# The route of the second scan stage cut in two pieces and moved to other ticks

## The chip, the cores and the metric

The kernel runs on one core of a Trainium2 chip. The metric is the device time of one execution in microseconds. Five engines run their own instruction streams beside one another and wait on semaphores: TensorE (PE in the profile, its weight loads PEld), VectorE (DVE), ScalarE (ACT), GpSimd (POOL) and SyncE (SP), which issues most DMAs. Indirect DMAs, which gather or scatter rows by a list of indices, are issued by GpSimd.

## The reference

Eight blocks are added to a residual of 4 x 1024 tokens with 256 features. The change is in the fifth, a state-space scan with a mixture of experts behind it:

```python
delta = softplus(x @ W_delta + b_delta); Bm = x @ W_B; Cm = x @ W_C      # 16 states
A = -exp(A_log)
def step(h, inp):
    bar_A = exp(minimum(d_t[..., None] * A, 10.0))
    bar_B = clip(d_t[..., None] * B_t[:, None, :], -10.0, 10.0)
    h = clip(bar_A * h + bar_B * x_t[..., None], -10000.0, 10000.0)
    y_t = sum(h * C_t[:, None, :], axis=-1) + x_t * D_param
...
probs = softmax(flat @ W_router); w2, idx2 = top_k(probs, 2)             # 4 experts
w2 = w2 / (sum(w2) + 1e-09)
moe = w2[:, 0, None] * all_out[idx2[:, 0], tok] + w2[:, 1, None] * all_out[idx2[:, 1], tok]
```

The kernel does not run every expert on every token. It sorts the scan's output rows by expert (two rows a token), and the experts run over tiles of 128 sorted rows.

## The kernel before, in words

The stage is `ssm1_stage`; its loops are those of the class `Scan`. The 4096 tokens are 8 chunks of 512, called chunk 0 to 7 here; a chunk is four tiles of 128 tokens. The scan of a chunk has 16 units, one for each state. In a unit GpSimd multiplies dt*u by B's row (the feed, L435, into a ring of six tiles `s_h`, three units ahead of the unit at hand), ScalarE makes two decays (L402), VectorE scans both halves of the 256 features (L370) and multiplies by C's row, in even units one half and in odd units both (L377), GpSimd the other half of an even unit (L444). TensorE adds the units up into y (L477), two units behind the others; a feed waits until the sum of the unit six before it has freed its tile. Chunks with an odd number go on from the state that the chunk before has left.

Beside the units run four "sides", generators that yield a tick and then issue some instructions. A chunk has 32 ticks, two to a unit. `Scan.program` puts an engine's sides into its queue at their ticks, in a fixed order at one tick: what is behind the scan (`back` of the chunk before), then `front` of the next chunk, then `early` of the one after. Every engine has one queue, in the order of the program text, so an instruction that waits holds up all behind it, the units too.

- `early(c)`: weights of the pair sums (ScalarE, L1015), the pair sums (TensorE, L1027), their addition to the residual and the norm's statistics (VectorE, L2350, L221), the norm's factors (GpSimd, L233 to L244), the normed rows (ScalarE, L2432), and eight gathers for the next chunk (GpSimd, L1005).
- `front(c)`: transposes (TensorE), xT, B and C, delta, softplus (ScalarE, L2452 to L2456), dt (VectorE, L2364), dt*u (GpSimd, L2509), its sums (ScalarE, L2462), three maxima (VectorE, L2360, L2367, L2370), their product and maximum (TensorE L2570, VectorE L2374), and from that the flag whether a clip can occur (GpSimd, up to L2520). VectorE reads the flag at the first unit of the chunk.
- `back(c)`: y is copied by ScalarE at tick 3 (L2473; only then can TensorE begin the next chunk's sums with the skip products, L472), turned, copied to the rows, and multiplied by the router's weights (L2595); ScalarE copies the logits (L2480).

`Ranks` makes the route of a part of the chunks. `vector_route` has 17 small operations that choose two experts for each token, then, with TensorE's product of the mask in between (`tensor_route`), 19 that give each row its place and norm the two weights. Each waits for the one before. Then `gpsimd_route` scatters the rows, two DMAs a tile (L1237). The parts are chunks 0 to 2, 3 to 5, 6, and 7. The first two are routed and scattered beside chunks 4 and 7: choice from tick 0 on, two operations a tick, places from tick 16, scatters from tick 21 (`TICKS`, `TICKS_G`, `TICKS_T`). After the scan all engines meet (`meet_all`), the parts 6 and 7 follow in `last_ranks`, a table of the tiles is made (L2253 to L2266), the weights of the experts are loaded and folded (L2643), and once all scatters have landed GpSimd gathers the rows for the experts (L2126).

Of the kernel before, what the change touches and what calls it, by code (L numbers as in the profile page):

```python
# [1074 lines left out]
class Ranks:  # L1075
# [50 lines left out]
    def vector_route(self, c, bank, normalise=False):  # L1126
        K, V, E, then = self.K, self.K.V, self.E, self.then
        i, n, tiles = self.part(c)
        e, size = V.e, self.sizes[i]
        p, a, b = (t[:, 0:n, :] for t in (self.p[i % 2], self.a, self.b))  # L1130
        oh = [t[:, 0:n, :] for t in self.oh]
        red, fl = self.red[:, 0:n], self.fl[:, 0:n]
# [29 lines left out]
        if self.capped:  # L1162
            then(e.tensor_tensor(b, oh[0], oh[1], ALU.add))
            yield 6
            e.scalar_tensor_tensor(mask, p, 0.0, b, ALU.is_gt, ALU.mult).then_inc(*self.masked.up())
        else:
            e.tensor_tensor(mask, oh[0], oh[1], ALU.add).then_inc(*self.masked.up())
        yield 7
# [60 lines left out]
    def gpsimd_route(self, c, bank, to=None, slots=SLOTS):  # L1229
        G, K = self.K.G, self.K  # L1230
        i, _, tiles = self.part(c)
        for t in range(tiles.start, tiles.stop):
            yield 7
            G.wait_ge(*self.routed.at(i))
            r = t // TPC % self.ring
            for j in range(2):
                G.e.indirect_dma_start(  # L1237
                    K.sorted_in if to is None else to,
                    bass.IndirectOffsetOnAxis(ap=self.where[j][:, t:t + 1], axis=0),
# [1040 lines left out]
def ssm1_stage(K, W):  # L2280
# [7 lines left out]
    ranks = Ranks(K, M0, E, (3, 3, 1, 1), T_ALL, [y_rows[:, chunk_tiles(c), :] for c in range(NC)], where, False)  # L2288
# [31 lines left out]
    def ranked_before(c):  # L2320
        return c - 1 if 0 < c < NC - 1 and ranks.part(c - 1) is not None else None
# [9 lines left out]
    def vector():  # L2331
# [13 lines left out]
        def early(c):  # L2345
            x4 = X[:, chunk_tiles(c), :]
            yield 10
# [3 lines left out]
            yield 11  # L2351
            V.wait_ge(*added.at(c))
            yield from ln.vector_stats(c, x4, 11)

        def front(c):
            r = c % 2
            yield 18
# [3 lines left out]
            yield 24  # L2361
# [3 lines left out]
            yield 25  # L2365
            V.wait_ge(*dt_made.at(c))
            V.e.tensor_reduce(stat[:, 0:1], dt[r][:], AX.XY, ALU.max).then_inc(*step.up())  # L2367
            yield 28
            V.wait_ge(*summed_up.at(c))
            V.e.tensor_reduce(stat[:, 1:2], sums[:], AX.X, ALU.max).then_inc(*bounded.up())  # L2370
            yield 30
# [39 lines left out]
        def back(c):  # L2411
            if ranked_before(c) is not None:
                yield from at_ticks(ranks.vector_route(c - 1, look, True), TICKS)

        sc.vector(None, clipped, early=early, front=front, back=back)

    def scalar():
# [7 lines left out]
        def early(c):  # L2425
            yield 0
            pairs.scalar_weights(c)
            yield 18
            S.wait_ge(*ln.made.at(c))
            S.wait_ge(*turned.at(c - 1))  # L2430
            for t in range(TPC):
                made = S.e.activation(xn[:, t, :], X[:, TPC * c + t, :], ACT.Identity,  # L2432
                                      bias=ln.addend[:, 0, t:t + 1], scale=ln.factor[:, 0, t:t + 1])
                yield 19 + t
            made.then_inc(*ln.used.up())

        def front(c):
            r = c % 2
            yield 13
# [4 lines left out]
            yield 15  # L2444
# [4 lines left out]
            yield 20  # L2449
# [7 lines left out]
            yield 27  # L2457
# [7 lines left out]
        def back(c):  # L2465
            rank = ranked_before(c)
# [1169 lines left out]
```

## Time and profile before

| what | us |
|---|---|
| median of 3 runs | 5479.54 (5471.48 to 5489.3) |
| the profiled execution | 5477.34 |
| its span in the profile | 5474.9 |
| busy: PE, DVE, POOL, ACT | 4027.3, 2888.8, 2526.4, 2220.8 |
| the scan of this stage, first scan of chunk 0 to last of chunk 7 | 2494.5 to 3091.4 |
| first gather of the expert rows | 3147.18 |

Starts and ends in the profile are counted in microseconds from the start of the span. An engine is busy while one of its instructions runs; an instruction that waits for a semaphore is not counted, one that is stopped on its way by another engine is. Square brackets behind an instruction tell how long its engine stood idle before it and which instruction released it. The durations of matmuls are modelled, and those of GpSimd are rough. "x2" in a row of the timeline means that two instructions were merged.

### The profile page before, as it was taken

How to read it: one execution, taken by the hardware profiler on the slowest of the kernel's cores; microseconds unless marked ns; L12 is line 12 of the kernel's file. 1: busy time of each engine (PE TensorE's matmuls, PEld its weight loads, DVE VectorE, ACT ScalarE, POOL GpSimd, SP SyncE). 2: the span in 40 equal slices, each digit the busy share in tenths (PEclk: the TensorE clock that was granted, in tenths of full speed). 3: DMA queues.
4: the chain of work that ended last, by engine and by line, in shares of the span. 5: the costliest groups of instructions: out<-in, count | busy, mean ns of one | idle time of the engine just before them, and what ended most of it. 6: DMA issues, size and time to landing. Idle time of an engine off the chain costs nothing.

```text
span 5474.9 us, 49155 instructions
## 1 busy us (share of the span) xinstructions
PE 4027.3 (74%) x14618; PEld 2263.6 (41%) x14620; DVE 2888.8 (53%) x5797; ACT 2220.8 (41%) x4003; POOL 2526.4 (46%) x2140
## 2 busy tenths in 40 slices
PE   6887888659757787986767499937936777778872
PEld 2333333347524455762323256534712222233562
DVE  6988999721156552117878622263244545455422
ACT  5565655211166652114545133321424444454141
POOL 5888999630133431017878622265051323132414
PEclk9999999779878888998878699959957777788896
DMA  6777655312200102224444411132442322211144
GB/s 177 201 202 198 178 145 145 110 63 100 69 16 16 31 23 71 86 65 133 134 118 134 131 45 46 42 111 80 135 108 46 60 36 44 36 36 34 67 128 133
DMA packets 382864, 510.64 MB, mean 93 GB/s; under 512 B 39945, under 2 KB 237102, under 8 KB 382526
## 3 DMA queue, kind: packets, MB, share of 16 engines
q1 hardware_dynamic: 337076, 410.50, 27.5%
q0 software_dynamic: 33984, 86.32, 5.3%
q10 hardware_dynamic: 11520, 10.49, 0.5%
q8 instruction: 123, 2.02, 0.2%
q14 instruction: 161, 1.32, 0.1%
HBM read 375.42 MB, written 138.28 MB: 94 GB/s over the span
## 4 chain that ended last, share of the span: by engine, by line
PE 32%; POOL 10%; DVE 8%; issue 7%; ACT 5%; DMA 4%; SPq 1%; POOLq 0%; DVEq 0%; ACTq 0%
PE s_gate_up L2148 7%; PE s_result_sum L2164 3%; PE s_hidden_sum L1570 3%; PE s_result_sum L1581 3%; PE s_out_sum L3463 2%; PE s_scores_T L3450 2%; POOL sorted_rows L943 2%; POOL s_gathered L963 2%; PE s_scores L3414 2%; POOL s_h L435 1%; DVE s_decay L370 1%; ACT s_weights_T L3269 1%; DMA s_rows<-sorted_rows 1%; DMA parts_of_max<-s_max_parts 1%; PE s_transposed L2138 1%
## 5 line engine op out<-in xcount | busy, mean ns | idle before, releaser
L477 PE MATMUL s_y_sum<-s_h,identity 128*128 128x512 f32 x1536 | 804.5, 662 | 239.8 <-POOL s_h L444 207.0
L435 POOL TENSOR_TENSOR s_h<-s_dtu,s_bc 128x1024 f32<-128x1024 f32 x384 | 904.4, 2368 | 102.5 <-PE s_y_sum L477 49.1
L402 ACT ACTIVATE s_decay<-s_dt,s_A 128x512 f32<-128x512 f32 x768 | 498.4, 682 | 391.7 <-DVE s_h L377 385.2
L477 PEld LDWEIGHTS s_y_sum<-s_h,identity 128*128 128x128 f32 x1536 | 304.1, 209 | 695.8 <-issue 320.3
L3269 ACT ACTIVATE s_weights_T<-s_scores_T 128x1024 f32<-128x1024 f32 (+3 forms) x384 | 300.3, 812 | 401.2 <-PE s_scores_T L3450 399.6
L2148 PE MATMUL s_gate_up<-s_w_gate_up,s_rowsT 128*128 x1184 | 423.8, 490 | 16.8 <-issue 16.5
L3333 POOL TENSOR_SCALAR_AFFINE_SELECT s_weights_T<-s_weights_T 128x256 f32<-128x256 f32 x256 | 104.3, 410 | 624.8 <-ACT s_weights_T L3269 622.7
L963 POOL DMA_INDIRECT s_gathered<-sorted_results,pick_row x192 | 199.9, 1041 | 410.6 <-SPq L113 339.8
L2207 DVE TENSOR_TENSOR s_mid<-s_act,s_gate_up 128x128 f32<-128x128 f32 (+1 forms) x228 | 92.7, 407 | 531.5 <-ACT s_act L2180 531.5
L370 DVE TENSOR_TENSOR_SCAN s_decay<-s_decay,s_carry,s_h 128x512 f32<-128x512 f32 x256 | 323.2, 1277 | 45.7 <-POOL s_clip_flag L2520 22.2
L444 POOL TENSOR_TENSOR s_h<-s_h,s_bc 128x512 f32<-128x512 f32 x256 | 328.1, 1282 | 37.7 <-DVE s_h L370 20.6
L377 DVE TENSOR_TENSOR s_h<-s_decay,s_bc 128x512 f32<-128x512 f32 x512 | 331.5, 667 | 0.0
L370 DVE TENSOR_TENSOR_SCAN s_decay<-s_decay,s_h 128x512 f32<-128x512 f32 x256 | 308.2, 1218 | 42.3 <-ACT s_decay L402 21.7
L1570 PE MATMUL s_hidden_sum<-s_rowsT,s_w_inter 128*128 128x320 f32 x1024 | 282.2, 437 | 0.9 <-ACT s_rowsT L1526 0.9
L1581 PE MATMUL s_result_sum<-s_w_exp_out,s_hidden 128*128 128x256 f32 x1280 | 279.1, 379 | 1.1 <-issue 1.1
L2148 PEld LDWEIGHTS s_gate_up<-s_w_gate_up,s_rowsT 128*128 128x128 f32 x1184 | 209.9, 192 | 141.1 <-issue 131.0
L3414 PE MATMUL s_scores<-s_keys,s_queries 96*128 96x512 bf16 (+3 forms) x550 | 194.5, 393 | 96.7 <-DVE s_maxima L3114 23.4
L3111 DVE CUSTOM_DVE_ANT_0 s_scores<-s_scores,s_mask_add 128x256 f32<-128x256 f32 (+2 forms) x380 | 189.3, 509 | 132.8 <-PE s_scores L3414 123.2
L3450 PE MATMUL s_scores_T<-s_queries,s_keys 99*128 99x512 bf16 (+3 forms) x768 | 216.7, 371 | 54.8 <-DMA s_queries<-parts_of_max 37.6
L1581 PEld LDWEIGHTS s_result_sum<-s_w_exp_out,s_hidden 128*128 128x128 f32 x1280 | 241.9, 190 | 34.3 <-issue 2.1
L1535 ACT ACTIVATE s_hidden<-s_hidden_sum 128x320 f32<-128x320 f32 x128 | 56.0, 437 | 467.5 <-PE s_hidden_sum L1570 467.5
L3114 DVE TENSOR_REDUCE s_maxima<-s_scores 128x1 f32<-128x512 f32 x170 | 117.3, 690 | 231.8 <-PE s_scores L3414 230.1
(523 smaller groups left out, 7975.8 us busy)
## 6 DMA issues: line engine op xcount, KB each, us to landing
s_bc<-s_bc_rows SPq DMA_DIRECT2D x384, 512.0 KB, 5.2
sorted_results<-s_result SPq DMA_DIRECT2D x228, 128.0 KB, 1.7
s_rows<-sorted_rows SPq DMA_DIRECT2D x160, 128.0 KB, 2.2
rows_by_expert<-zeros SPq DMA_DIRECT2D x16, 1024.0 KB
s_w_inter<-in_L_ffn_experts_inter SPq DMA_DIRECT2D x16, 1024.0 KB, 5.2
s_w_exp_out<-in_L_ffn_experts_out SPq DMA_DIRECT2D x16, 1024.0 KB, 8.8
s_queries<-parts_of_q SPq DMA_DIRECT2D x96, 128.0 KB, 4.5
s_keys<-parts_of_k SPq DMA_DIRECT2D x96, 128.0 KB, 7.6
```

The lines of the kernel that those rows point to most:

```text
L370: V.e.tensor_tensor_scan(decay if d < k else self.h[r][:, d, :], decay, self.h[r][:, d, :], self.carry[:, i, d:d + 1] if c % CPB else 0.0, ...
L377: V.e.tensor_tensor(self.h[r][:, d, :], self.decay[:, (2 * g + d) % 4, :], self.bc[r][:, 1, :], ALU.mult).then_inc(*(self.weighed_v if d = ...
L402: S.e.activation(self.decay[:, (2 * g + d) % 4, :], dt[q // self.passes % 2][:, at, :], ACT.Exp, scale=A[:, at, g % ns:g % ns + 1]).then_i ...
L435: G.e.tensor_tensor(self.h[r][:], dtu[q // self.passes % 2][:, at:at + 2, :], mid(self.bc[r][:, 0, :], 2), ALU.mult).then_inc(*self.fed.up())
L444: G.e.tensor_tensor(h, h, self.bc[g % self.RING][:, 1, :], ALU.mult).then_inc(*self.weighed_g.up())
L477: made = T.e.matmul(self.y[:, d, :], ident[:], self.h[r][:, d, :], start=False, stop=g % ns == ns - 1)
L963: G.e.indirect_dma_start(self.got[s][i][:], None, K.sorted_out, bass.IndirectOffsetOnAxis(ap=K.pick_row[i][:, t:t + 1], axis=0), bounds_ch ...
L1570: made = T.e.matmul(hb[half][:, 0:HALF], w_in[r][:, k, i * P:(i + 1) * P], xsT[r][:, k, half * HALF:(half + 1) * HALF], start=k == 0, stop ...
L1581: made = T.e.matmul(ob[n % 2][:, 0:D], hT[:, i, t * P:(t + 1) * P], w_out[r][:, i, :], start=i == 0, stop=i == KI - 1)
L2148: made = T.e.matmul(self.gb[j % 2][:, at:at + n], self.xT[j % 2][:, k, :], self.gu_flat[:, bass.ds(expert[j] * (DT * 2 * F) + (k * 2 * F + ...
L3269: S.e.activation(PT[n % 2][:, 2 * pair:2 * pair + 2, o:CH], st[pair][:, :, o:CH], ACT.Exp, scale=HD ** -0.5).then_inc(*weighed.up())
L3450: made = T.e.matmul(st[pair][:, i, o:CH], KS[u % 2][:, h, kt * P:(kt + 1) * P], QS[u % 2][:, h, qh * CH + o:(qh + 1) * CH], start=True, st ...
```

## The change

`vector_route` is cut in two generators. `vector_choose` makes the choice, up to the mask, and `vector_place` the places and the normed weights. The parts are now chunks 0 and 1, 2 and 3, 4 and 5, 6, and 7. The choice of a part runs beside the chunk that follows its last one, in ticks 21 to 31, as soon as the logits are there; its places beside the chunk after that, from tick 7 on at 0.6 tick an operation. So beside chunks 2, 4, 6 and 7 there is a choice, beside 3, 5 and 7 places. GpSimd scatters tile 0 beside chunk 3, tiles 1 to 4 beside chunk 4, 5 to 7 beside chunk 5, 8 to 11 beside chunk 6 and 12 to 15 beside chunk 7, a tile every seven ticks; the other 16 tiles follow after the engines have met, with the places of chunk 6, the choice and the places of chunk 7.

All other sides get new ticks. The front begins at tick 2 (before, 11) and ends with the flag at tick 24.5 (before, 31). The norm's side moves from ticks 6 to 18 to ticks 24 to 31. The turned y and the logits move from ticks 25 to 30 to ticks 16 to 20.5. The copy of y stays at tick 3, the gathers begin at tick 1 instead of 2.

```diff
     def vector_route(self, c, bank, normalise=False):
+        yield from self.vector_choose(c)
+        yield from self.vector_place(c, bank, normalise)
+
+    def vector_choose(self, c):
...
-    def gpsimd_route(self, c, bank, to=None, slots=SLOTS):
...
+    def gpsimd_scatter(self, tiles, to, slots):
+        G = self.K.G
+        for t in tiles:
             yield 7
-            G.wait_ge(*self.routed.at(i))
+            G.wait_ge(*self.routed.at(self.part_of[t // TPC]))
...
-    ranks = Ranks(K, M0, E, (3, 3, 1, 1), T_ALL, ...)
+    ranks = Ranks(K, M0, E, (2, 2, 2, 1, 1), T_ALL, ...)
...
-    TICKS = {5: (0, 0.5), 6: (2, 0.5), 7: (16, 0.5)}
-    TICKS_G, TICKS_T = {7: (21, 1)}, {6: (14.5, 0)}
+    TICKS = {5: (21, 1), 6: (23.5, 0.5), 7: (7, 0.6)}
+    SCATTERED = {2: range(1), 3: range(1, 5), 4: range(5, 8), 5: range(8, 12), 6: range(12, 16)}
+    IN_SCAN = 16
...
         def back(c):
-            if ranked_before(c) is not None:
-                yield from at_ticks(ranks.vector_route(c - 1, look, True), TICKS)
+            if c < NC - 1:
+                yield from merged(*[at_ticks(ranks.vector_place(c - 1, look, True), TICKS)] if ranked(c - 1) else [],
+                                  *[at_ticks(ranks.vector_choose(c), TICKS)] if ranked(c) else [])
...
         def back(c):
-            if ranked_before(c) is not None:
-                yield from at_ticks(ranks.gpsimd_route(c - 1, None, K.ssm_rows, E * T_ALL), TICKS_G)
+            tiles = SCATTERED.get(c, ())
+            if tiles:
+                yield from at_ticks(ranks.gpsimd_scatter(tiles, K.ssm_rows, E * T_ALL), {7: (25 if c == 2 else 3, 7)})
...
+        work = {"V": lambda: (ranks.vector_place(c - 1, lambda k: places[0], True), ranks.vector_choose(c),
+                              ranks.vector_place(c, lambda k: places[1], True)),
+                "S": lambda: (ranks.scalar_route(c, None),),
+                "G": lambda: (ranks.gpsimd_scatter(range(IN_SCAN, NT), K.ssm_rows, E * T_ALL),),
...
```

The ticks (`yield` lines) of the sides, before and after; the first `back` in the diff is VectorE's, the second GpSimd's:

| engine | side | before | after |
|---|---|---|---|
| VectorE | early | 10, 11 | 26, 26.5 |
| VectorE | front | 18, 24, 25, 28, 30 | 10, 13.5, 15, 20.5, 23 |
| ScalarE | early | 0, 18 | 13, 31 |
| ScalarE | front | 13, 15, 20, 27 | 4, 6.5, 9.5, 18 |
| ScalarE | back | 3, 27, 30 | 3, 17.5, 20.5 |
| GpSimd | early | gathers 2, 9, 16, 23; factors 16 | gathers 1, 8, 15, 22; factors 30 |
| GpSimd | front | 25, 31 | 15, 24.5 |
| TensorE | early | 6 | 24 |
| TensorE | front | 11, 14, 17, 29 | 2, 5, 8, 21.5 |
| TensorE | back | ranks 14.5; 25, 29 | ranks 5.5; 16, 19 |

## Rows read from the trace of the kernel before

**Rows 1.** Windows, one for each chunk: length, busy time (instructions) of engines, clock, DMA.

```profile
2494.51:2562.46 67.95, 49.28 (x110) 20.12 (x110) 56.62 (x71) 37.60 (x79) 64.93 (x46) 0.85 0.45 136
2562.46:2633.44 70.98, 50.97 (x133) 24.47 (x134) 58.57 (x70) 34.88 (x57) 60.23 (x44) 0.83 0.46 132
2633.44:2703.22 69.78, 53.85 (x142) 25.91 (x141) 56.73 (x71) 39.75 (x84) 61.01 (x44) 0.88 0.50 139
2703.22:2773.76 70.54, 52.11 (x137) 24.78 (x136) 58.56 (x71) 34.91 (x57) 60.41 (x44) 0.85 0.54 134
2773.76:2891.27 117.51, 64.42 (x146) 30.03 (x144) 82.21 (x106) 40.37 (x85) 82.70 (x66) 0.75 0.38 111
2891.27:2956.70 65.43, 49.02 (x131) 24.02 (x132) 58.59 (x70) 34.56 (x57) 53.76 (x38) 0.82 0.44 126
2956.70:3016.68 59.98, 49.17 (x126) 22.25 (x125) 53.84 (x61) 35.61 (x72) 51.74 (x32) 0.89 0.51 143
3016.68:3091.40 74.72, 36.92 (x70) 14.69 (x68) 70.83 (x92) 20.52 (x33) 47.90 (x30) 0.76 0.35 95
```

The engines' order in these rows is PE, PEld, DVE, ACT, POOL; the DMA's share and GB/s come last.

**Rows 2.** Waits of the stage: who waited <- for whom: us, times, longest.

```profile
DVE s_stat L2370 <- ACT s_softplus L2462: 36.6, 8, 12.3
...
DVE s_decay L370 <- POOL s_clip_flag L2520: 22.2, 3, 16.2
```

**Rows 3.** Timeline of POOL in chunk 2: start, us, instruction, [idle before <- releaser].

```profile
2685.70 1.00 POOL L1005 DMA_INDIRECT s_pair<-sorted_results,pick_row  x1 [0.30 <-issue]
```

**Rows 4.** Timeline of POOL in chunk 4, the first scatter.

```profile
2840.78 1.05 POOL L1237 DMA_INDIRECT rows_by_expert<-s_y_rows,s_row_of  x1 [10.09 <-DVE s_row_of L1206]
```

**Rows 5.** Timeline of DVE in chunk 2, the first scan of unit 4.

```profile
2645.97 1.22 DVE L370 TENSOR_TENSOR_SCAN s_decay<-s_decay,s_h 128x512 f32<-128x512 f32 x1
```

**Rows 6.** Timeline of DVE in chunk 4: first scans of units 5, 8 and 13, one operation.

```profile
2805.01 1.22 DVE L370 TENSOR_TENSOR_SCAN s_decay<-s_decay,s_h 128x512 f32<-128x512 f32 x1
...
2817.43 1.19 DVE L370 TENSOR_TENSOR_SCAN s_decay<-s_decay,s_h 128x512 f32<-128x512 f32 x1
...
2822.66 5.77 DVE L1184 TENSOR_TENSOR s_count_before<-s_cumulated,s_totals 128x4 f32<-128x4 f32 x1
...
2848.68 2.33 DVE L370 TENSOR_TENSOR_SCAN s_decay<-s_decay,s_h 128x512 f32<-128x512 f32 x2
```

**Rows 7.** Timeline of DVE in chunk 7: first scans of units 5, 8 and 13.

```profile
3042.86 2.45 DVE L370 TENSOR_TENSOR_SCAN s_decay<-s_decay,s_carry,s_h 128x512 f32<-128x512 f32 x2
...
3052.91 1.27 DVE L370 TENSOR_TENSOR_SCAN s_decay<-s_decay,s_carry,s_h 128x512 f32<-128x512 f32 x1
...
3080.38 2.47 DVE L370 TENSOR_TENSOR_SCAN s_decay<-s_decay,s_carry,s_h 128x512 f32<-128x512 f32 x2 [0.25 <-DVE pick_weight L1219]
```

**Rows 8.** Groups of the stage: count | busy us, mean ns | idle before, releasers.

```profile
L435 POOL TENSOR_TENSOR s_h<-s_dtu,s_bc 128x1024 f32<-128x1024 f32 x128 | 299.8, 2355 | 39.4 <-PE s_y_sum L477 39.0
L477 PE MATMUL s_y_sum<-s_h,identity 128*128 128x512 f32 x512 | 276.3, 681 | 115.1 <-POOL s_h L444 90.7 <-DVE s_h L377 24.2
```

**Rows 9.** Timeline of PE in chunk 2: skip products, and B and C.

```profile
2642.65 3.43 PE L472 MATMUL s_y_sum<-s_xT,s_skip_diagonals 128*128 128x512 f32 x4 [6.55 <-ACT s_y L2473]
...
2661.70 1.90 PE L2554 MATMUL s_front<-s_xT,s_w_bc 128*32 128x512 f32 x4 [0.39 <-ACT s_xT L2443]
```

**Rows 10.** Timelines of POOL and DVE behind the scan.

```profile
3101.40 1.29 POOL L444 TENSOR_TENSOR s_h<-s_h,s_bc 128x512 f32<-128x512 f32 x1
...
3112.83 0.17 DVE L1136 TENSOR_REDUCE s_route_red<-s_probs 128x4 f32<-128x16 f32 x1 [21.45 <-SPq L113]
...
3120.61 0.97 POOL L1237 DMA_INDIRECT rows_by_expert<-s_y_rows,s_row_of  x1 [10.34 <-DVE s_row_of L1206]
...
3136.04 5.03 POOL L1237 DMA_INDIRECT rows_by_expert<-s_y_rows,s_row_of  x1 [0.30 <-issue]
...
3147.18 1.06 POOL L2126 DMA_INDIRECT s_rows<-rows_by_expert,s_rows_at  x1 [2.27 <-DMA rows_by_expert<-s_y_rows,s_row_of]
```

**Rows 11.** Timeline of PE ahead of the scan: the second chunk's pair sums.

```profile
2458.89 6.55 PE L1027 MATMUL s_front<-s_pair,s_pair_weights 128*128 128x256 f32 x16 [9.74 <-ACT s_pair_weights L1015]
```

More of the change, by code:

```diff
@@ L1167, in vector_route, with vector_place @@
             e.tensor_tensor(mask, oh[0], oh[1], ALU.add).then_inc(*self.masked.up())
+    def vector_place(self, c, bank, normalise=False):
+        K, V, E, then = self.K, self.K.V, self.E, self.then
+        i, n, tiles = self.part(c)
+        e, size = V.e, self.sizes[i]
+        p, a, b = (t[:, 0:n, :] for t in (self.p[i % 2], self.a, self.b))
+        oh = [t[:, 0:n, :] for t in self.oh]
+        red, fl = self.red[:, 0:n], self.fl[:, 0:n]
+        weight = [w[:, tiles] for w in K.pick_weight]
         yield 7
@@ L2287, in ssm1_stage @@
     where = [M0.sb(f"row_of{i}", [P, NT], I32) for i in range(2)]
-    ranks = Ranks(K, M0, E, (3, 3, 1, 1), T_ALL, [y_rows[:, chunk_tiles(c), :] for c in range(NC)], where, False)
+    ranks = Ranks(K, M0, E, (2, 2, 2, 1, 1), T_ALL, [y_rows[:, chunk_tiles(c), :] for c in range(NC)], where, False)
     slot_rows = M0.sb("slot_rows", [P, SLOT_TILES])
@@ L2535, in early @@
         def early(c):
-            yield 6
+            yield 24
             banks_free()
@@ L2579, in back @@
         def back(c):
-            if ranked_before(c) is not None:
-                yield from at_ticks(ranks.tensor_route(c - 1, take), TICKS_T)
-            yield 25
+            if c < NC - 1 and ranked(c - 1):
+                yield from at_ticks(ranks.tensor_route(c - 1, take), {6: (5.5, 0)})
+            yield 16
             T.wait_ge(*sc.y_taken.at(c))
@@ L2620, in ssm1_stage @@
     weights_here, folded = K.event(16, "dma"), K.event()
-    late = range(NC - 2, NC)
     def last_ranks(engine):
-        for c in late:
-            rank_bank = banks[3 if c == late[0] else 0][:]
-            route = {"V": lambda: ranks.vector_route(c, lambda k: rank_bank, True), "S": lambda: ranks.scalar_route(c, None),
-                     "G": lambda: ranks.gpsimd_route(c, None, K.ssm_rows, E * T_ALL),
-                     "T": lambda: ranks.tensor_route(c, lambda k, until: rank_bank)}[engine]
-            Side(route()).until(1 << 30)
+        c = NC - 1
+        places = [banks[0][:], banks[3][:]]
+        work = {"V": lambda: (ranks.vector_place(c - 1, lambda k: places[0], True), ranks.vector_choose(c),
+                              ranks.vector_place(c, lambda k: places[1], True)),
+                "S": lambda: (ranks.scalar_route(c, None),),
+                "G": lambda: (ranks.gpsimd_scatter(range(IN_SCAN, NT), K.ssm_rows, E * T_ALL),),
+                "T": lambda: (ranks.tensor_route(c - 1, lambda k, until: places[0]),
+                              ranks.tensor_route(c, lambda k, until: places[1]))}[engine]
+        for part in work():
+            Side(part).until(1 << 30)
     def weights():
```

79 lines of the change are left out of this document (39 added, 40 removed).

## The prediction

> **What bounds the kernel now.** I read the page for the span and its fortieths, then the second scan stage chunk by chunk: windows for the busy time of each engine, the waits of the stage, and VectorE's and GpSimd's own order of work. A scan of VectorE opens each chunk of 16 units, so the first column of [rows 1] gives the chunk lengths: 68.0, 71.0, 69.8, 70.5, 117.5, 65.4, 60.0 and 74.7 us for chunks 0 to 7, together 596.9. Two stand out, 4 and 7; beside them the two routes run.
>
> VectorE is busy 56.6 to 58.6 us in an ordinary chunk, so 11 to 13 us of each of chunks 0 to 3 are waits. [Rows 2] has the two that matter: for ScalarE's sums of dt*u (36.6 us, 8 times), and for GpSimd's clip flag at the start of a chunk (22.2 us). GpSimd is nearly full at the same time: 61.0 us busy in chunk 2, and the second half of a gather starts 0.30 us behind the first [rows 3], so that with eight gathers its program is 61.0 + 2.4 = 63.4 us long. The flag couples the two: it comes last in GpSimd's chunk, at tick 31, behind the feeds of the next three units. VectorE waits for it; then GpSimd, three units ahead, waits in its turn for the ring of six units. Each chunk pays GpSimd's whole program and that wait.
>
> Chunk 4 pays more. Choice and places cost VectorE time, and the scatters of 12 tiles, two DMAs each, stand in GpSimd's queue: the first waits 10.09 us for its places [rows 4], the rest hold up feeds, dt*u and flag (12.3 and 16.2 us, the longest waits in [rows 2]).
>
> **What the route costs beside a scan.** Four ordinary units take 2645.97 - 2633.44 = 12.5 us in chunk 2 [rows 1, 5], so one takes 3.13. VectorE is busy 1.84 us longer in chunk 3, whose scans start from a carried state, so a unit of an odd chunk takes 3.25. Five units are 15.65 or 16.25 us. With the choice they took 2805.01 - 2773.76 = 31.25 in chunk 4 and 26.2 in chunk 7 [rows 1, 6, 7]: the choice costs 15.6 and 9.95 us. With the places, 31.25 in chunk 4, of which some 2.8 are the front's (estimate), and 27.5 in chunk 7 [rows 6, 7]: 12.8 and 11.2. All four pieces: 49.5 us. Their 72 operations at 0.2 us would be 14; the rest is that an operation with both inputs in SBUF stops while GpSimd works: one of four columns took 5.77 us [rows 6]. The Trainium skill ("SBUF — State Buffer", Who interferes with whom) says that such an instruction and a GpSimd instruction that reads SBUF exclude each other, and the second waits until the first finishes. The trace agrees that it stops, but 5.77 us is longer than one feed's 2.36 [rows 8]. By that rule half a feed for each of ten operations, two times in three, beside 3.6 us of their own would make a piece 11.5 us, and the sum 6 us lower than mine.
>
> **The change, part by part.**
> 1. *More pieces in the scan.* Choices beside chunks 2, 4, 6 and 7, places beside 3, 5 and 7: seven pieces where there were four. At the mean prices 4 x 12.8 + 3 x 12.0 = 87.2, less 2.5 for operations of 32 columns instead of 48 (estimate), 84.7. That is +35.2 us; at the lower prices 71, at the higher 98.
> 2. *Earlier front, later norm.* The sums are asked for a unit and a half after they are started, the bound's product likewise, and the flag is made at tick 24.5. These waits go in all chunks. What is late next is GpSimd's program: in chunk 1, 63.4 against 58.6, I leave 5 us; in chunk 2 up to tick 21, 7 us, as VectorE's load comes only after it; 2 us in chunk 0 (estimates). From then on VectorE has the longer program, and the three units of lead cover chunk 4 (63.4 + 8 scatters of 1.3 = 73.8 us). If they do not, chunk 4 costs up to 10 us more.
> 3. *New waits.* TensorE's skip products start 9.2 us into chunk 2 and take 3.43 [rows 9], as they wait for ScalarE's copy of y at the end of unit 1. Behind them stand two units' sums (0.68 a product, pipelined [rows 8]; 0.9 a unit), the B/C product of 1.90 [rows 9] and now the ranks' product, at some 16.4 us. VectorE's places start at tick 7, after four units or 13.0 us; they stop there, and the scans queued behind them, and with these the ring. In chunks 4 and 6 the same chain, with delta's products and softplus, makes dt late at tick 14. At tick 21 VectorE asks for logits that ScalarE copies only after the decays of that unit. That is three waits of the first kind, two of the second, four of the third. No row shows them; the nearest is the wait for the sums, 36.6 / 8 = 4.6 us [rows 2]. So 0 to 4.6 each, and not below 0, since nothing is taken away. I take 3 us for the first five, by 16.4 - 13.0, and 2 for the others, 23 us (0 to 41). Loading the flag costs about 1 us at each of five starts.
>    Idle time after: 2 + 5 + 7 + 23 + 5 = 42 us. Before: 596.9 less 49.5 and less the ordinary work, 451.6 ([rows 1], VectorE's column, with 56.7 for chunk 4 and 16 units of 3.25 for chunk 7), is 95.8. So -53.8.
> 4. *The scatters.* In the scan 16 tiles instead of 24, spread over chunks 3 to 7, each a chunk behind its places; after the scan 32 DMAs instead of 16. Before, GpSimd's last multiplication stands behind eight scatter DMAs until 3101.40, and VectorE goes on at 3112.83 [rows 10], 21.4 us after its last unit (end of chunk 7's window). With no scatters there it is the 11.4 us from that multiplication's start, less its 1.3 and four products of 0.68: 7.4. That is -14.0. From 3112.83 to the first gather of the expert rows 34.4 us pass: a wait for places, 16 scatters 1.29 apart, the landing. After it 0.3 + 32 x 1.29 + 4.1 (one scatter takes 5.03 us instead of 0.97) + 2.27 to land = 47.8: +13.4 [rows 10]. VectorE's remaining places and choice, 12 us, and its table, 5, are hidden behind these 41 us. Without that cover they would add at most the 7.8 us that the first of the 16 stands behind 3112.83 now.
> 5. *Prologue.* The first chunk's front no longer stands behind the second chunk's pair sums of 6.55 us [rows 11]; instead the first norm's factors stand behind four more gathers (5.2 us), and the first feeds behind the second norm. Between -2 and +6; I take the middle, +2.
>
> Sum: 35.2 - 53.8 - 14.0 + 13.4 + 2 = -17.2 us. The profiled execution took 5477.34 us, its span 5474.9; so 5460.1. The median of the runs is 2.2 higher: **5462 us**. By chunks 59, 64, 78, 74, 75, 74, 72 and 82 us.
>
> **The rivals.** A measurement of this kernel can tell about 0.3%, 16.4 us, from no change: faster is below 5463, slower above 5496.
> - *Chains at the shared port (slower).* The choice now stands beside the norm's statistics and GpSimd's gathers, flag and scatters. If each of the seven pieces meets one chain like that of 5.77 us beyond its price, +39 us: 5501. It decides for slower from 5 us per piece, 17 instead of 12. For it: that row, and chunk 4's choice. Against: chunk 7's pieces. The rule of the Trainium skill named above ("SBUF — State Buffer", Who interferes with whom) speaks for this one too, as the change puts more such operations beside GpSimd.
> - *GpSimd stays the bound; the retiming frees nothing.* If its three units of lead are lost in the ring as now, chunks 0 to 2 keep their lengths, and the 18 us that part 2 takes off chunks 0 and 1 and off chunk 2 up to its choice are lost: 5480. For it: 61.0 us busy of chunk 2's 69.8. Against: the flag was behind three feeds, and is not any more.
> - *Cheaper pieces, fewer waits.* All pieces at the lower prices, -13.7, and half of the 23 us: 5437. For it: smaller operations, further apart. Against: TensorE's late skip products.
>
> **How the numbers follow.** Forecast 0.47 (itself 5446 to 5478), chains 0.15, GpSimd 0.19, cheaper 0.19. Faster: the cheaper case and 0.29 of the forecast's 0.47, 0.48. Same: the other 0.18 and GpSimd, with 0.01 of it slower: 0.36. Slower: 0.16. The range takes in the ends of the prices (-14, +13), of the waits (-23, +18) and of the prologue (-4, +4), which rarely fall together: 5433 to 5492, with the cheaper case inside and most of the chains outside.
>
> **What would show it.** Right: no wait for the flag; chunk 4 near 75 us; VectorE's longest waits now at the copy of the totals (tick 7), at dt and at the first maximum of the choice; scatters in chunks 4 to 7 without a wait; 32 after the scan in some 45 us. Wrong: choices of 17 us, chunks 0 and 1 still above 67 us, or GpSimd's feeds as VectorE's main releaser in chunks 3 to 6.

## The result, and the profile after

The change makes the kernel slower: a median of 5525.87 us (5512.73 to 5538.86, ten runs) beside 5483.47 us for the kernel before, a ratio of 1.0079 [1.0066, 1.0091]. The forecast was 5462 us, in a range of 5433 to 5492. The profiled execution took 5523.25 us, its span is 5521.2.

All of it lies in this stage: the stage is 45.8 us longer, the span 46.3. Its length is taken from the first addition of the pair sums to the residual to the first gather of the expert rows, as that addition lies anywhere between 2442.6 and 2456.6 us in the profiles of this study. First, the addition in the timeline of VectorE in the kernel before; the gather is in [rows 10].

```profile
2449.26 1.22 DVE L2350 TENSOR_TENSOR residual<-residual,s_front 128x1024 f32<-128x1024 f32 x1 [7.51 <-PE s_front L1027]
```

The same stretch in the changed kernel: timelines of VectorE, GpSimd and ScalarE, from the first addition over the first scan and the first operation behind the scan to the first gather.

```profile
2446.75 1.22 DVE L2367 TENSOR_TENSOR residual<-residual,s_front 128x1024 f32<-128x1024 f32 x1 [7.39 <-PE s_front L1027]
...
2493.73 1.22 DVE L2367 TENSOR_TENSOR residual<-residual,s_front 128x1024 f32<-128x1024 f32 x1 [6.47 <-PE s_front L1027]
...
2498.79 9.26 POOL L435 TENSOR_TENSOR s_h<-s_dtu,s_bc 128x1024 f32<-128x1024 f32 x4
...
2498.87 2.07 ACT L2450 ACTIVATE s_xn<-residual,s_rn_addend,s_rn_factor 128x256 f32<-128x256 f32 x4 [13.87 <-POOL s_rn_addend L244]
...
2502.26 2.52 ACT L402 ACTIVATE s_decay<-s_dt,s_A 128x512 f32<-128x512 f32 x4
...
2504.77 1.23 DVE L370 TENSOR_TENSOR_SCAN s_decay<-s_decay,s_h 128x512 f32<-128x512 f32 x1 [7.97 <-issue]
...
3142.22 0.17 DVE L1185 COPY s_totals<-s_transposed 128x16 f32<-128x16 f32 x1 [11.14 <-PE s_transposed L1264]
...
3166.83 4.75 POOL L1252 DMA_INDIRECT rows_by_expert<-s_y_rows,s_row_of  x1 [0.30 <-issue]
...
3190.47 1.05 POOL L2140 DMA_INDIRECT s_rows<-rows_by_expert,s_rows_at  x1 [2.28 <-DMA rows_by_expert<-s_y_rows,s_row_of]
```

The windows of its chunks, columns as in [rows 1]; VectorE's busy time is the third engine's.

```profile
2504.77:2567.95 63.18, 45.35 (x98) 17.03 (x97) 56.62 (x70) 33.86 (x73) 57.29 (x39) 0.85 0.45 134
2567.95:2637.11 69.16, 52.97 (x140) 24.90 (x140) 58.72 (x72) 35.50 (x59) 62.68 (x49) 0.88 0.49 143
2637.11:2714.05 76.94, 57.38 (x140) 26.49 (x140) 65.69 (x89) 40.86 (x87) 62.58 (x45) 0.83 0.44 128
2714.05:2800.27 86.22, 59.96 (x139) 27.31 (x138) 72.91 (x90) 33.74 (x56) 60.73 (x46) 0.76 0.38 109
2800.27:2880.66 80.39, 58.34 (x140) 26.19 (x140) 70.29 (x88) 40.85 (x87) 70.93 (x53) 0.84 0.49 138
2880.66:2968.37 87.71, 56.93 (x139) 26.97 (x138) 74.79 (x91) 33.73 (x56) 56.50 (x42) 0.78 0.37 103
2968.37:3045.49 77.12, 53.70 (x122) 23.18 (x122) 65.29 (x79) 36.67 (x74) 62.94 (x41) 0.78 0.43 126
3045.49:3131.08 85.59, 48.33 (x95) 20.37 (x95) 75.26 (x93) 21.88 (x35) 46.05 (x28) 0.74 0.28 80
```

| stretch, us | before | after | change | forecast |
|---|---|---|---|---|
| first addition to first scan | 45.2 | 58.0 | +12.8 | +2 |
| first scan to the end of the last unit | 596.9 | 626.3 | +29.4 | -18.6 |
| end of the last unit to the first operation behind the scan | 21.4 | 11.1 | -10.3 | -14.0 |
| from there to the first gather | 34.4 | 48.3 | +13.9 | +13.4 |
| sum | 697.9 | 743.7 | +45.8 | -17.2 |

The miss of 63 us is 48 us in the scan, 10.8 in the prologue and 4 behind the scan. In the scan VectorE is busy 539.6 us (the eight numbers above). Less the 451.6 us of ordinary work this leaves 88.0 for the route, where 84.7 were forecast. The idle time is 626.3 - 539.6 = 86.7 us, where 42 were forecast: this is the miss. The waits of the scan (who waited, for whom: us, times, longest) name most of it:

```profile
PE s_front L2615 <- ACT s_y_rows L2495: 61.3, 7, 14.1
...
DVE s_dt L2381 <- ACT s_softplus L2474: 23.5, 5, 5.4
...
DVE s_bound L2391 <- PE s_front L2590: 15.6, 6, 4.9
...
DVE s_route_red L1139 <- ACT s_probs L2499: 13.8, 4, 3.5
DVE s_totals L1185 <- PE s_front L1264: 13.4, 3, 5.4
```

VectorE's four together are 66.3 us. TensorE's row on top is the one to follow. In chunk 1 the timelines of TensorE, ScalarE and VectorE show what it does:

```profile
2599.49 1.04 PE L2607 MATMUL s_front<-identity,s_y 128*128 128x128 f32 x8
2600.37 2.74 PE L477 MATMUL s_y_sum<-s_h,identity 128*128 128x512 f32 x6
2610.70 3.57 PE L2615 MATMUL s_front<-s_w_router,s_y 128*128 128x4 f32 x16 [7.59 <-ACT s_y_rows L2495]
2614.13 5.24 PE L477 MATMUL s_y_sum<-s_h,identity 128*128 128x512 f32 x6
2619.30 0.81 PE L2590 MATMUL s_front<-identity,s_stat 128*1 128x128 f32 x6
...
2608.40 1.30 ACT L402 ACTIVATE s_decay<-s_dt,s_A 128x512 f32<-128x512 f32 x2 [2.25 <-DVE s_h L377]
2609.64 1.00 ACT L2495 ACTIVATE s_y_rows<-s_front 128x1024 f32<-128x1024 f32 x1
...
2620.16 0.55 DVE L2391 TENSOR_REDUCE s_bound<-s_front 1x3 f32<-1x384 f32 x1 [4.29 <-PE s_front L2590]
```

The turned y is there at 2600.5. ScalarE copies it at 2609.64, behind decays that had waited for VectorE. TensorE stands 7.59 us at the logits' product, with six products of the sums (one and a half units) and the bound's product behind it, and VectorE stands 4.29 us at the bound. Behind the stop TensorE also runs at the lower of its two clock levels: from 2603 to 2610 us it works 0.11 us, from 2610 to 2614 the granted clock is 0.50 (1.2 GHz), and the six products take 5.24 us, where six took 2.74 ahead of the stop. One tick number does not name one time. In the code ScalarE's tick 2i comes after the decays of unit i+2, for which VectorE must have ended unit i; TensorE's tick 2i comes in the sums of unit i-2. TensorE's tick 19 therefore lies some two units ahead of ScalarE's tick 17.5.

### The profile page after: what moved, and what is told of

Same layout as the page of the kernel before. It is cut to its first block, busy times and chain, and to the rows that moved or that the text cites. A ratio compares the mean times of both kernels' runs of the same rounds, so it can differ in the third digit from the quotient of the medians.

```text
span 5521.2 us, 49216 instructions
## 1 busy us (share of the span) xinstructions
PE 4056.2 (73%) x14620; PEld 2268.2 (41%) x14622; DVE 2932.8 (53%) x5833; ACT 2219.5 (40%) x4004; POOL 2527.4 (46%) x2140
## 4 chain that ended last, share of the span: by engine, by line
PE 26%; DVE 9%; POOL 6%; issue 5%; ACT 4%; DMA 3%; SPq 0%; DVEq 0%; POOLq 0%; ACTq 0%
PE s_gate_up L2162 7%; PE s_result_sum L2178 3%; PE s_out_sum L3486 2%; PE s_scores_T L3473 2%; DVE s_decay L370 2%; POOL sorted_rows L943 2%; POOL s_gathered L963 2%; PE s_scores L3437 2%; PE s_y_sum L477 1%; ACT s_weights_T L3292 1%; DMA parts_of_max<-s_max_parts 1%; DVE s_h L377 1%; PE s_transposed L2152 1%; DMA s_rows<-sorted_rows 1%; PE s_mid_transposed L2171 1%
## 5 line engine op out<-in xcount | busy, mean ns | idle before, releaser
L477 PE MATMUL s_y_sum<-s_h,identity 128*128 128x512 f32 x1536 | 825.1, 675 | 221.7 <-POOL s_h L444 149.6
```

Of the source, the lines that this page charges most:

```text
L477: made = T.e.matmul(self.y[:, d, :], ident[:], self.h[r][:, d, :], start=False, stop=g % ns == ns - 1)
```

## The experiments

Theory *queues*: the excess idle time comes from such offsets between the queues, and ticks alone give it back. Rival *full machine*: VectorE's waits only show where another engine is the bound, and come back elsewhere. Rival *pieces*: the route costs more than its price beside the scan (the shared port). Stage and scan are the stretches of the table above; "before, beside it" is the median of the kernel before, run along with each kernel.

| kernel | median us | before, beside it | ratio | stage us | scan us |
|---|---|---|---|---|---|
| before | | | | 697.9 | 596.9 |
| after | 5525.87 | 5483.47 | 1.0079 [1.0066, 1.0091] | 743.7 | 626.3 |
| rows early | 5499.76 | 5483.33 | 1.0028 [1.0018, 1.0037] | 720.3 | 604.3 |
| dt late | 5520.51 | 5483.33 | 1.0057 [1.0040, 1.0074] | 740.5 | 623.0 |
| places late | 5515.72 | 5483.33 | 1.0050 [1.0031, 1.0070] | 726.6 | 610.5 |
| parts only | 5500.83 | 5483.33 | 1.0027 [1.0016, 1.0038] | 722.5 | 623.9 |
| three waits | 5497.22 | 5488.28 | 1.0012 [1.0003, 1.0022] | 709.1 | 600.6 |
| softplus late | 5501.32 | 5488.28 | 1.0023 [1.0012, 1.0034] | 709.4 | 600.5 |
| chunk 7 free | 5486.27 | 5488.28 | 0.9994 [0.9982, 1.0005] | 694.6 | 579.3 |
| one part | 5456.85 | 5488.28 | 0.9929 [0.9911, 0.9947] | 664.0 | 537.1 |
| one part, chain | 5446.44 | 5475.97 | 0.9950 [0.9933, 0.9967] | 663.6 | 538.2 |
| old ticks, one part | 5476.05 | 5475.97 | 1.0002 [0.9992, 1.0012] | 698.2 | 574.3 |
| all behind | 5440.00 | 5475.97 | 0.9941 [0.9924, 0.9958] | 655.6 | 500.4 |
| all behind, fold cut | 5437.37 | 5476.30 | 0.9927 [0.9910, 0.9944] | 653.0 | 500.5 |

Four more kernels were run once each, so only their traces are used: fold cut (5441.94 us, stage 661.0), and the three variants of the last experiment (5432.29, 5426.23 and 5427.11 us).

**Rows early.**

```diff
-            yield 17.5
+            yield 15
             S.wait_ge(*y_turned.at(c))
...
-            yield 20.5
+            yield 18.5
             S.wait_ge(*logit_made.at(c))
```

> The changed kernel with ScalarE's copy of the turned y at tick 15 instead of 17.5 and its copy of the logits at 18.5 instead of 20.5; nothing else. Theory of the offset: ScalarE's tick 18 comes after VectorE's unit 9, TensorE's tick 19 after VectorE's unit 7, so TensorE stands at the logits' product (61.3 us in 7 chunks) with the sums and the bound's product behind it, and VectorE pays for it at the bound (4.1 to 4.9 us in chunks 1, 3, 5) and at the first maximum of the choice (3.5 us, four times). Then TensorE's wait at the logits falls below 25 us, those seven waits of VectorE together from 27 to under 8, and the run is 15 to 25 us shorter than the changed kernel's 5523. Theory of the full machine: the waits are only where a bound of another engine shows; they come back at the feeds, at dt or at the sums, and the run is less than 8 us shorter.

The stage is 23.4 us shorter. In the waits TensorE's stop at the logits is nearly gone, that of the choice is not listed any more, and the bound's is down from 15.6:

```profile
PE s_front L2615 <- ACT s_y_rows L2495: 2.7, 2, 1.5
...
DVE s_dt L2381 <- ACT s_softplus L2474: 19.9, 5, 5.4
DVE s_totals L1185 <- PE s_front L1264: 11.8, 3, 4.8
...
DVE s_bound L2391 <- PE s_front L2590: 6.5, 3, 5.2
```

Two numbers on ScalarE give back half of what the change lost: the theory of the queues holds here. The lower clock stays in chunk 1: here too the granted clock is 0.50 from 2610 to 2615 us.

**Dt late.**

```diff
-            yield 13.5
+            yield 15.5
             V.wait_ge(*log_made.at(c))
```

(and one unit later each: the maximum of dt, dt*u; the turning of y at 17)

> The changed kernel with dt one unit later: VectorE's dt at tick 15.5 instead of 13.5, its maximum at 17, GpSimd's dt*u at 17, TensorE's turning of y at 17 instead of 16. Theory of the chain: VectorE asks for dt 3.7 to 5.5 us before softplus is there in chunks 0, 1, 2, 4 and 6, 23.5 us together; one unit later (3.13 to 3.25 us) 7 or 8 us are left of it, and the run is 12 to 18 us shorter than the changed kernel's 5523. Theory of the full machine: the time comes back at the sums and the bound behind it, each a step later, and the run is within 6 us of the changed kernel.

The wait for dt goes, but the stage is 3.3 us shorter only. First in the waits of VectorE is now

```profile
DVE s_decay L370 <- ACT s_decay L402: 27.6, 6, 6.2
```

ScalarE stands at delta's products and makes softplus ahead of the decays; the decays are late instead of dt. The time comes back elsewhere, as the full machine has it, but through the order of ScalarE's queue.

**Places late.**

```diff
-    TICKS = {5: (21, 1), 6: (23.5, 0.5), 7: (7, 0.6)}
+    TICKS = {5: (21, 1), 6: (23.5, 0.5), 7: (10, 0.6)}
```

> The changed kernel with the places from tick 10 instead of 7. Theory of the chain: the three waits at the copy of the totals (5.1, 5.4 and 2.9 us) go, as TensorE's product of the ranks ends 5 us behind VectorE's tick 7 and VectorE has one and a half units more to do; the run is 8 to 13 us shorter than the changed kernel's 5523. Rival: TensorE's bank is read later, so delta's products and with them softplus and dt come later; dt takes the wait over, and the run is the same within 4 us.

The waits for the ranks fall from 13.4 to 2.2 us, the stage is 17.1 us shorter, and dt does not take them over.

**Parts only.**

```diff
-    ranks = Ranks(K, M0, E, (3, 3, 1, 1), T_ALL, ...)
+    ranks = Ranks(K, M0, E, (2, 2, 2, 1, 1), T_ALL, ...)
```

(on the kernel before)

> The kernel before with nothing but its parts cut to chunks 0 and 1, 2 and 3, 4 and 5, 6, 7: all ticks are the old ones, a route's choice and places stand beside one chunk (3, 5 and 7), each with 16 scatters. It separates the smaller parts from the new ticks. If the smaller parts cost (six pieces at 12.5 us and more where four were, as the shared port would have it), it is slower than the kernel before by 10 to 30 us and the new ticks are not to blame. If the new ticks cost, it is level with the kernel before or faster: two pieces more, +25 us, against the waits of chunk 4 that go with its 24 scatters and its three long waits, -25 to -40; 5460 to 5480.

Chunks 3, 5 and 7 take 110.9, 98.5 and 76.3 us, and chunk 4 falls from 117.5 to 70.0: the stage is 24.6 us longer than before. The smaller parts cost by themselves, under the old ticks, about the price of the two pieces that are added (24.8); VectorE is busy 20.1 us longer in the scan (516.0 for 495.9). The loss is over half as large as the 45.8 us of the whole change.

**Three waits.** Rows early and places late together, and

```diff
-            yield 30
+            yield 32
             ln.gpsimd_factors(c)
...
-            yield 31
+            yield 32
             S.wait_ge(*ln.made.at(c))
```

> The changed kernel with ScalarE's copies of the turned y and of the logits at ticks 15 and 18.5, the places from tick 10, and, new, the last step of the norm (GpSimd's factors, ScalarE's normed rows) at tick 32, by which these steps of the second chunk leave the prologue and follow the first scans. Theory that the waits add: -26 and -10 us, as each change gave by itself, and -7 for the prologue (first scan at 2497 to 2499 instead of 2504.8): 5480 to 5488. Theory that one wait takes the place of the other: 5492 to 5502, and the first scan earlier is paid back in chunk 0, where TensorE then waits for the normed rows.

The stage is 709.1 us, 34.6 shorter than after. Of it -7.5 are the prologue (first scan 50.5 us behind the first addition instead of 58.0); chunk 0 gives back 3.7 (66.9 instead of 63.2), as the second norm now stands in it. The scan's 25.7 are less than 22.0 + 15.8 of the two single runs: the waits overlap in part. VectorE's idle time in the scan falls by 33.3 us (86.7 to 53.4), but its busy time rises by 7.6 (539.6 to 547.2), as the same operations take longer. With all three the stage is still 11.2 us longer than before.

**Softplus late.**

```diff
-            yield 9.5
+            yield 11.5
             S.wait_ge(*delta_made.at(c))
```

(on three waits; dt at 16, dt*u at 17.5, bound, flag, turned y and logits a unit later, choice from 22.5)

> The kernel with three waits mended, and ScalarE's softplus a unit later (tick 11.5 instead of 9.5), with dt at 16, dt*u at 17.5, the bound and the flag a unit later, the turned y and the logits a unit later too, and the choice from 22.5. Theory: with dt alone a unit later the wait moved to the decays (27.6 us), as ScalarE itself stood 3 us at delta's products and then made softplus ahead of the decays. When ScalarE asks for delta a unit later it does not stand, and neither dt (20 us) nor the decays are waited for: 12 to 18 us less than the kernel with three waits mended. Rival: softplus with its two table loads (5.8 us) stands ahead of the decays wherever it is put; within 5 us.

The wait for dt has gone, but the stage is as long as that of three waits, 709.4: the pair sums stand behind the later bound (25.3 us, of them 6.5 in the prologue).

```profile
DVE residual L2367 <- PE s_front L1027: 25.3, 6, 6.5
DVE s_decay L370 <- ACT s_decay L402: 12.2, 10, 2.3
```

**Chunk 7 free.** On three waits; the places of chunks 4 and 5 and the choice of chunk 6 move behind the scan:

```diff
-            if c < NC - 1:
+            if c < NC - 2:
                 yield from merged(...)
```

> The kernel with three waits mended; the places of chunks 4 and 5 and the choice of chunk 6 are taken out of chunk 7 and made behind the scan. Priced by VectorE's busy time a piece beside the scan costs 9 to 16 us, behind it (0.2 us an operation) 3.6 to 4 us, hidden behind the scatters but for the first. Chunk 7 then takes 56 to 60 us instead of 80, the first scatter comes 4 to 6 us later: 15 to 20 us less than the kernel with three waits mended. Rival: GpSimd's feeds and scatters, not VectorE's pieces, set chunk 7; then less than 8 us.

Chunk 7 takes 54.7 us instead of 76.0. Behind the scan the first places come later (VectorE waits 13.6 us instead of 9.5) and stand ahead of all scatters, so 14.5 us are left. The pieces do set chunk 7.

**One part.** On three waits:

```diff
-    ranks = Ranks(K, M0, E, (2, 2, 2, 1, 1), T_ALL, ...)
+    ranks = Ranks(K, M0, E, (3, 3, 2), T_ALL, ...)
...
-    IN_SCAN = 16
+    IN_SCAN = 12
...
-        return 0 <= c < NC - 1 and ranks.part(c) is not None
+        return c == 2
```

> The kernel with three waits mended, but parts of three, three and two chunks: beside the scan only the first part's choice (chunk 3) and places (chunk 4), with 12 tiles scattered beside chunks 4 to 7; the two other parts are routed behind the scan. Five of seven pieces leave the scan: of 88 us that they cost in VectorE's time some 28 stay, and two of three waits for ranks and three of four for logits go; behind the scan there are 8 more scatter DMAs at 1.29 us, and 7 to 9 us of the second part's route that nothing covers. 40 to 55 us less than the kernel with three waits mended, and faster than both kernels. Rival: the pieces fill time in which VectorE would wait for GpSimd's feeds or TensorE; 10 to 25 us less.

45.1 us shorter, as forecast, and faster than both kernels.

**One part, chain.** Softplus late on one part, with the pair sums at 26.5 and their addition at 28.

> The kernel with one part beside the scan, with the later softplus of before (11.5, dt 16, dt*u 17.5, bound and flag a unit later, turned y and logits a unit later), and with the pair sums at 26.5 and their addition at 28, as the addition became the next wait (25 us) where only the softplus was moved. Theory of the queues: the waits for dt (27.7 us in six chunks) go and nothing takes their place: 12 to 20 us less than the kernel with one part, 5437 to 5445. Rival: each step put later makes the next one late, or GpSimd's program of 61 to 63 us in a chunk is what is left; within 6 us of that kernel.

The wait for dt has gone and the stage is the same within 0.4 us (663.6). Decays (14.5 us), GpSimd's feeds (11.8) and the bound (9.8) have taken its place. So moving ticks alone gains nothing in these chunks.

**Old ticks, one part.** The kernel before with parts (3, 3, 2), the first routed where it was.

> The kernel before, all ticks as they were, with parts of three, three and two chunks and only the first part routed beside the scan (chunk 4, as before); the others behind it. It asks whether the gain of the kernel with one part is that of the route alone, or needs the new ticks too. Route alone: against the kernel before, chunk 7 loses 21 us of pieces, the last multiplication its 14 us behind scatters; behind the scan 24 more scatter DMAs (31 us) and 7 to 9 us of uncovered route; chunk 4 stays at 117. So 5480 to 5495. If it came near 5457, the new ticks would have no part in the gain.

Level with the kernel before (698.2): the scan is 22.6 us shorter, the way behind it as much longer. With the mended new ticks the same parts give 664.0. The mended new ticks do free time, 34 us here and 13 with five parts (722.5 to 709.1, though with one piece more and eight tiles less beside the scan). The changed kernel lost more than that to its pieces (24.6 us in parts only) and to the offset of ScalarE's ticks (23.4 in rows early).

**All behind.** On one part:

```diff
-    ranks = Ranks(K, M0, E, (3, 3, 2), T_ALL, ...)
+    ranks = Ranks(K, M0, E, (4, 4), T_ALL, ...)
...
-    IN_SCAN = 12
+    IN_SCAN = 0
```

> The kernel with one part beside the scan, with two parts of four chunks and both routed behind the scan: no piece and no scatter beside a scan. It prices a routed part in the scan as a whole: choice and places (32 us of VectorE's time over the ordinary work in chunks 3 and 4, with 24 scatter DMAs in chunks 4 to 7) against 24 more scatter DMAs behind it, 31 us. If only VectorE's pieces cost in the scan, the run is level with the kernel with one part, 5452 to 5462. If the scatters hold up GpSimd's feeds too, the scan gives back more, and the run is 8 us or more shorter.

The stage is 8.4 us shorter still: one part's choice, places and 24 scatter DMAs cost more beside the scan than the 31 us of scatters that they add behind it. The windows of chunks 1 to 3, with no route:

```profile
2567.76:2632.87 65.11, 50.63 (x139) 23.23 (x140) 58.47 (x71) 35.65 (x59) 60.85 (x45) 0.92 0.49 147
2632.87:2697.28 64.41, 50.21 (x138) 22.72 (x137) 56.70 (x71) 38.79 (x81) 60.24 (x44) 0.92 0.52 148
2697.28:2762.18 64.90, 54.30 (x140) 24.41 (x140) 58.54 (x71) 35.65 (x59) 60.97 (x44) 0.87 0.53 148
```

VectorE is busy 451.55 us in this scan of 500.4, which confirms the 451.6 us taken as ordinary work. GpSimd is busy 60 to 61 of 64 to 65 us, and its gathers follow one another 0.30 us behind: its program, 63.4 us by the prediction's count, is within 2 us of the chunk's length.

**Fold cut.** On one part:

```diff
-        V.e.tensor_tensor(flat, flat, last(gain[:].rearrange("p e k -> p (e k)"), D), ALU.mult)...
+        for e in range(E):
+            for k in range(F // P):
+                made = V.e.tensor_tensor(w_d[:, e, k, :], w_d[:, e, k, :], gain[:, e, k:k + 1].to_broadcast([P, D]), ALU.mult)
```

> The kernel with one part beside the scan, with VectorE's one product of the down weights by the gains (128x4096, 4.43 us) cut into 16 of 128x256. In every profile one scatter DMA behind the scan takes 4.3 to 5.0 us on GpSimd instead of 1, and it lies within that product. If the instruction on VectorE holds up the DMA's issue until it ends, no scatter DMA takes over 1.8 us now and the first gather comes 3 us earlier, counted from the first scatter behind the scan. If the long DMA has another cause (the queue, the memory), one of over 4 us stays.

Timelines of VectorE and GpSimd, first the kernel with one part:

```profile
3078.43 4.43 DVE L2666 TENSOR_TENSOR s_w_down<-s_w_down,s_inner_gain 128x4096 f32<-128x4096 f32 x1 [1.52 <-DMA s_w_down<-in_L_attn_a_Wd]
...
3079.38 4.33 POOL L1252 DMA_INDIRECT rows_by_expert<-s_y_rows,s_row_of  x1 [0.30 <-issue]
```

and with the product cut:

```profile
3069.47 5.50 DVE L2667 TENSOR_TENSOR s_w_down<-s_w_down,s_inner_gain 128x256 f32<-128x256 f32 x16 [0.83 <-DMA s_w_down<-in_L_attn_a_Wd]
...
3072.43 1.04 POOL L1252 DMA_INDIRECT rows_by_expert<-s_y_rows,s_row_of  x1 [0.30 <-issue]
```

From the first scatter behind the scan to the first gather 53.3 us pass instead of 56.6, and no scatter among them takes over 1.1 us.

**What sets the chunks then.** Four kernels on all behind, with the product cut: as it is; GpSimd's multiplication over 64 columns (the scan's rows are then not the reference's); softplus and what hangs on it late, as in one part, chain; both.

```diff
+                n = 64 if self.passes == 1 else CH
-                G.e.tensor_tensor(h, h, self.bc[g % self.RING][:, 1, :], ALU.mult)...
+                G.e.tensor_tensor(h[:, 0:n], h[:, 0:n], self.bc[g % self.RING][:, 1, 0:n], ALU.mult)...
```

> The kernel with all routes behind the scan, with the product of the down weights cut into 16. It joins the two gains: the first gather 3 us earlier than with all routes behind the scan, by the scatter DMA that no longer stops; 5433 to 5440. In chunks 0 to 4 VectorE is busy 56.7 to 58.5 of 64.4 to 66.9 us and waits some 30 us for dt in all, GpSimd is busy 57.7 to 61. These two are told apart by the three kernels that follow.

> The kernel with all routes behind the scan and the cut product; GpSimd's multiplication by C's row covers 64 columns of 512, so the rows that leave the scan are not the reference's and only the scan's length is read. GpSimd has about 7 us less in each chunk. If GpSimd's program alone sets chunks 0 to 4 (64 to 65 us, its 61 busy and 2.4 of gaps between gathers), they fall by 5 to 7 us. If the wait for dt alone sets them, they stay within 1 us. If both stand nearly level, they fall by 1 to 3 us and VectorE's wait for dt stays 4 to 5.5 us a chunk.

> The kernel with all routes behind the scan and the cut product, with softplus, dt, the bound and the logits a unit later and the pair sums at 26.5. The wait for dt goes. If it alone set chunks 0 to 4, they fall by 4 to 5 us to 60; if GpSimd does too, they stay within 1.5 us of 64 to 66, and VectorE's waits for GpSimd's feeds and for decays take the place, as in the kernel with one part.

> Both: GpSimd's multiplication by C's row over 64 columns (the scan's rows are not the reference's; only its length is read) and softplus, dt, bound and logits a unit later. If the two stood level, each hiding the other, chunks 0 to 4 fall by 4 to 6 us below those of the kernel with all routes behind the scan, more than both single edits together. If a third thing (TensorE's sums, ScalarE's decays) sets them, they stay above 62 us.

| chunks 0 to 4, first scan to the first of chunk 5, us | as it is | chain late |
|---|---|---|
| GpSimd's multiplication whole | 326.8 | 330.2 |
| over 64 columns | 315.7 | 313.2 |

With some 7 us less work for GpSimd a chunk is 2.2 us shorter, and VectorE's wait for dt stays (30.7 us beside 30.2). The chain alone gains nothing, with the other edit it gains 0.5 a chunk. So GpSimd's work is one bound of a chunk with eight gathers, and the wait for dt shows only behind it; but with both mended a chunk still takes 62.6 us against VectorE's 56.7 to 58.5. There the decays are the longest wait of VectorE (12.8 us), and GpSimd waits 59.3 us for TensorE's sums. Which of these is the third bound stays open.

## Why the prediction failed

The step that failed is the idle time that parts 2 and 3 leave to VectorE in the scan: 42 us were forecast, 86.7 measured.

- *More pieces* (part 1, +35.2): right in sum, in part by luck. By VectorE's busy time over an ordinary chunk (56.7 in chunks 2 and 4, 58.6 in 3 and 5 [rows 1], 53.8 in 6, 52.0 in 7) choices cost 9.0, 13.6 and 11.5 us in chunks 2, 4 and 6, places 14.3 and 16.2 in chunks 3 and 5, both together 23.3 in chunk 7: 88 us for 84.7. No choice came near 17 us, so the chains at the shared port, as the rival priced them, are not the cause of the miss. But the old pieces, 49.5 us in the sum, were priced by length, which holds waits too. By VectorE's busy time they cost 44.3 (495.9 less 451.6), 11.1 each for 12.6 now. So by this one measure its work beside the scan rose by 43.6 us, and its idle time fell by 14.2 (100.9 to 86.7), where 53.8 were forecast. What the part left out is the other place: behind the scan a choice of four tiles takes 3.8 us (3145.88 to 3149.68), under scatters.
- *Earlier front* (part 2): that the flag's wait goes held, and the wait for the sums is at most 0.6 us a time. That the wait for the bound's product goes in all chunks failed first: it is 15.6 us, 4.1 to 4.9 in chunks 1, 3 and 5, as TensorE stands at the logits. The 14 us left to GpSimd's program hardly show under the other waits, but come back as soon as those are mended: chunk 1 takes 64.7 us with rows early, 65.1 without any route, for 64 forecast.
- *New waits* (part 3, 23 us): nine were counted, of 3 and 2 us; there are twelve of these kinds, of 50.7 us. The ranks took 13.4 (9 forecast), the logits 13.8 (8), dt 23.5 in chunks 0, 1, 2, 4 and 6 (6, in chunks 4 and 6). The forecast followed TensorE's queue for dt only where ranks stood in it. The chain of softplus alone is late by a unit, with ScalarE's ticks two units behind TensorE's. The idle time came to 86.7 us, not 42; rows early and places late take 22 and 16 us off the scan, and three waits, with both, 25.7: over half of the 44.7 missed. For the rest no run here has an edit that gives it back.
- *Scatters* (part 4): +13.9 for +13.4 behind the scan, and all in-scan scatters without a wait for places. The terms add up to 47.9, not 47.8; 48.3 were measured. The tail fell by 10.3 instead of 14.0.
- *Prologue* (part 5, +2): +12.8. The range was set by what stands ahead of the first norm and the first feeds. Left out was ScalarE: the second chunk's normed rows at tick 31 stand ahead of the scan's first decays, and wait for pair sums, norm and factors (13.87 us); the decays start only at 2502.26, the first scan at 2504.77. Three waits gives back 7.5 of the 10.8 us missed; the other 3.3 stay open.
- *Chunks*: 59, 64, 78, 74, 75, 74, 72, 82 forecast; 63.2, 69.2, 76.9, 86.2, 80.4, 87.7, 77.1, 85.6 measured. Chunks 3 and 5, with places, miss most, by 12 and 14 us. Chunk 4 near 75 us was too low by 5, and chunk 1, at 69.2, is over the 67 that the prediction named as a sign against it.
- *Rivals*: slower came, as the chains had it, but not by their cause. GpSimd as the bound was wrong for the changed kernel, where VectorE waits 3.0 us for its feeds; with all routes behind the scan its work is one bound, worth 2.2 us a chunk. Cheaper pieces and fewer waits are refuted by the 88 and 50.7 us.

## What to carry to other kernels

Before an order is written by tick numbers, work out for each engine which unit of the critical engine a tick waits for; two steps that feed each other need that offset between their numbers. A step that costs three times as much beside the bound engine as behind it, where transfers hide it, belongs behind it, even if the transfers then stand in the open. And a wait is a price only when nothing stands level behind it: moving dt took 20 to 30 us of waits away four times and gained almost nothing.

## What the runs showed of the hardware

A small operation of VectorE with both inputs in SBUF can wait for several GpSimd instructions, not only for one. Timelines of both engines in chunk 5 of the changed kernel:

```profile
2929.71 5.98 DVE L1231 TENSOR_TENSOR pick_weight<-pick_weight,s_route_red 128x8 f32<-128x8 f32 x1
...
2937.14 0.16 DVE L1231 TENSOR_TENSOR pick_weight<-pick_weight,s_route_red 128x8 f32<-128x8 f32 x1
...
2929.81 1.27 POOL L444 TENSOR_TENSOR s_h<-s_h,s_bc 128x512 f32<-128x512 f32 x1
2931.03 4.64 POOL L435 TENSOR_TENSOR s_h<-s_dtu,s_bc 128x1024 f32<-128x1024 f32 x2
```

The eight columns end at 2935.69, GpSimd's three instructions, without a gap between them, at 2935.67. The next operation of the same form takes 0.16 us. An operation of 32 columns in chunk 4 took 4.82 us, from 2848.36 to the end of such a run at 2853.13. But a run does not always count as one. In chunk 3 two operations meet two feeds without a gap between them:

```profile
2741.08 2.29 DVE L1198 TENSOR_TENSOR s_route_a<-s_route_a,s_cumulated 128x32 f32<-128x32 f32 x1
2743.40 2.24 DVE L1205 TENSOR_TENSOR s_route_a<-s_route_a,s_first_row 128x32 f32<-128x32 f32 x1
...
2740.95 2.35 POOL L435 TENSOR_TENSOR s_h<-s_dtu,s_bc 128x1024 f32<-128x1024 f32 x1 [1.56 <-PE s_y_sum L477]
2743.26 2.34 POOL L435 TENSOR_TENSOR s_h<-s_dtu,s_bc 128x1024 f32<-128x1024 f32 x1
```

Here the first operation ends with the first feed (2743.37 and 2743.30), the second with the second (2745.64 and 2745.60). What decides between the two stays open. It works the other way too: the scatter DMA of 4.33 us ends at 3083.71, 0.85 us behind VectorE's product of the weights (3082.86), as if it had begun with that end; with the product cut in 16 the DMAs beside it take 1.04. The Trainium skill ("SBUF — State Buffer", Who interferes with whom) says that an instruction of VectorE with two SBUF inputs and a GpSimd instruction that reads SBUF exclude each other. The rows of both engines agree with the exclusion: each of these operations ends with a GpSimd instruction, to 0.07 us. In this case the issue of an indirect DMA is held up as well.
